# Low-rank experts of q, k and v: from all eight, gated, to the two chosen, fetched for each sample

## The edit

The weights V and U of q, k and v of all experts are no longer held in SBUF. For each group SP reads the indices of the chosen experts (two for each of four samples) into a register, one after the other, and starts two transfers for each: the V of q, k and v (128 partitions x 384 B) into v_sel, and U with the singular values (16 partitions x 3,084 B) into its 16 rows of u_sel. XV is then, for each of q, k, v, eight products of 128x32 weights with the 114 columns of one sample in fp32, each sample into its own 32 rows of one bank. Its operand x_plain is an fp32 copy of the transposed x that ACT makes in XT. VectorE spreads the result over the four samples' columns with factors w_sel that are zero off the sample's own rows; these come from a second small transpose in G. In the lists, G part 1 goes from the third quarter to the second, and XV part 2 to the head of the next iteration. The fp32r high and low parts of V are no longer made.

```diff
 # MIXTURE_ORDER, pe
-        ("AV", 0, 0), ("S", 0, 1), ("OV", -1), ("QK", 1, 0), ...
+        ("AV", 0, 0), ("S", 0, 1), ("XV", 1, 2), ("OV", -1), ("QK", 1, 0), ...
-        ("AV", 0, 1), ("S", 0, 2), ("QK", 1, 2), ("G", 2, 0), ("TN", 0, 1), ("OUT", 0, 0), ("M", 0, 3),
+        ("AV", 0, 1), ("S", 0, 2), ("QK", 1, 2), ("G", 2, 0), ("TN", 0, 1), ("G", 2, 1), ("OUT", 0, 0), ("M", 0, 3),
-        ("AV", 0, 2), ("S", 0, 3), ("G", 2, 1), ("V", 1, 0), ("TN", 0, 2), ("OUT", 0, 1), ("M", 1, 0),
+        ("AV", 0, 2), ("S", 0, 3), ("V", 1, 0), ("TN", 0, 2), ("OUT", 0, 1), ("M", 1, 0),
-        ("AV", 0, 3), ("S", 1, 0), ("G", 2, 2), ("XV", 2, 0), ("TN", 0, 3), ("OUT", 0, 2), ("M", 1, 1),
-        ("OM", -1, 3), ("XV", 2, 1), ("XV", 2, 2), ("MT", 1, 1), ("TC", 0, 3),
+        ("AV", 0, 3), ("G", 2, 2), ("S", 1, 0), ("XV", 2, 0), ("TN", 0, 3), ("OUT", 0, 2), ("M", 1, 1), ("XV", 2, 1),
+        ("OM", -1, 3), ("TC", 0, 3), ("MT", 1, 1),
 # XV on TensorE
-                    products = []
+                        x_ready.wait(pe, g, KC - 1)
+                        v_selected.wait(pe, g, 2 * G - 1)
                     for kc in range(KC):
-                        at = (slice(None), kc)
-                        products += split_products("vT_" + PROJ[n], at, g % 2, at, True)
-                    accumulate(ps[:, 0:GT], *products).then_inc(xv_filled.sem, 1)
+                        for s in range(G):
+                            rows = v_sel[:, 2 * s:2 * s + 2].rearrange("p i (r c) -> p (i r) c", r=R)
+                            mm = nc.tensor.matmul(ps[2 * R * s:2 * R * (s + 1), 0:T],
+                                                  rows[:, :, n * KC + kc], x_plain[:, kc, s * T:(s + 1) * T],
+                                                  start=kc == 0, stop=kc == KC - 1, skip_group_check=True)
+                    mm.then_inc(xv_filled.sem, 1)
 # XT on ScalarE
+                        if is_mixture(g):
+                            xv_filled.wait(act, g - 1, 2)
+                            nc.scalar.activation(x_plain[:, kc], ring("XT", g, kc)[:, 0:GT], ACT.Copy
+                                                 ).then_inc(x_ready.sem, 1)
 # G on VectorE, last part
-                        for i in range(4):
-                            nc.vector.tensor_scalar(cT[:, i, span(g)], ps[:, 0:G], col("svals", i), None,
-                                                    ALU.mult).then_inc(cT_ready.sem, 1)
+                        nc.vector.tensor_scalar(cT[:, 3, span(g)], ps[:, 0:G], col("svals", 3), None,
+                                                ALU.mult).then_inc(cT_ready.sem, 1)
+                        u_selected.wait(dve, g, 2 * G - 1)
+                        xvs_ready.wait(dve, g - 1, 2)
+                        for i in range(3):
+                            nc.vector.tensor_scalar(w_sel[:, i], ps[:, G:2 * G], u_sel[g % 2][:, 3 * D + i:3 * D + i + 1],
+                                                    None, ALU.mult).then_inc(cT_ready.sem, 1)
 # SP
+                def select(g):
+                    top_ready.wait(sp, g, 1)
+                    xv_filled.wait(sp, g - 1, 2)
+                    v_filled.wait(sp, g - 2, 1)
+                    for s in range(G):
+                        for i in range(2):
+                            chosen = sp.value_load(topi[s:s + 1, i:i + 1], min_val=0, max_val=E - 1)
+                            at = slice((2 * s + i) * R, (2 * s + i + 1) * R)
+                            sp.dma_start(v_sel[:, 2 * s + i], A["v_sel"][chosen]).then_inc(v_selected.sem, 16)
+                            sp.dma_start(u_sel[g % 2][at], A["u_sel"][chosen]).then_inc(u_selected.sem, 16)
+
+                for g in range(NG, NG + 3):
+                    select(g)
                 for g in range(NG, LAST):
+                    if g + 3 <= LAST:
+                        select(g + 3)
                     res_ready.wait(sp, g, G - 1)
```

More of the change, by code:

```diff
@@ L50 @@
 NCOLS = 22
-MIXES, RESTS = 8, 7
+MIXES, RESTS = 5, 4
+SEL = G * 2 * R
+VSEL, USEL = 3 * KC * R, 3 * D + 3
 ROWS = ("bproj", "g2", "b2", "ob")
@@ L197 @@
     pe=(
-        ("AV", 0, 0), ("S", 0, 1), ("OV", -1), ("QK", 1, 0), ("TN", 0, 0), ("M", 0, 2), ("OM", -1, 0), ("QK", 1, 1),
+        ("AV", 0, 0), ("S", 0, 1), ("XV", 1, 2), ("OV", -1), ("QK", 1, 0), ("TN", 0, 0), ("M", 0, 2), ("OM", -1, 0), ("QK", 1, 1),
         ("MT", 0, 2), ("TC", 0, 0),
@@ L306, in layer_event @@
             return LayerEvent(sem(f"{name}_lin"), sem(f"{name}_mix"), per_group)
-        hid, ident, upper, lower, plain, u_w = (k[n] for n in ("hid", "ident", "upper", "lower", "plain", "uT"))
+        hid, ident, upper, lower, plain, v_sel = (k[n] for n in ("hid", "ident", "upper", "lower", "plain", "v_sel"))
         wraw, wg, xvo_high, xvo_low, gwide, cT = (
@@ L324, in network @@
         two = sb("two", [128, PCH, 2])
[L325 to L328, removed]
+        with ExitStack() as first:
+            wsum, ybias, yt, *z = (first.enter_context(nc.sbuf_tensor(name, [128, D], F32))
+                                   for name in ("wsum", "ybias", "yt", "z0", "z1"))
+        x_plain = sb("x_plain", [128, KC, GT])
+        w_sel = sb("w_sel", [128, 3, G])
+        gown = sb("gown", [G, G, 2, R])
+        sb("z_rest", [128, 5 * D - KC * GT - 3 * G - SEL])
+        u_sel = [sb(f"u_sel{p}", [SEL, USEL]) for p in range(2)]
         pstat = sb("pstat", [128, BLOCKS, 2, 6])
@@ L443, in network @@
         h1_ready, lg_filled = mixture_event("h1_ready"), mixture_event("lg_filled")
-        top_ready, gate = mixture_event("top_ready", 2), mixture_event("gate", 9)
+        top_ready, gate = mixture_event("top_ready", 2), mixture_event("gate", 10)
         gexp_ready = mixture_event("gexp_ready")
@@ L454, in network @@
         mpart = mixture_event("mpart", 2 * G)
+        v_selected, u_selected = mixture_event("v_selected", 2 * G, 16), mixture_event("u_selected", 2 * G, 16)
+        x_ready = mixture_event("x_ready", KC)
         w_loaded, cols_loaded, rows_loaded = sem("w_loaded"), sem("cols_loaded"), sem("rows_loaded")
@@ L562, in QK @@
                             pe.wait_ge(lin_lower, 3)
+                        if g == NG:
+                            pe.wait_ge(w_lower, 3)
                     cols = slice(cc * 128, (cc + 1) * 128)
@@ L570, in QK @@
                             xvs_ready.wait(pe, g, tensor)
-                        products.append((u_w[name][:, cols], xvs[tensor][:]))
+                        products.append((u_sel[g % 2][:, tensor * D + cc * 128:tensor * D + (cc + 1) * 128], xvs[tensor][:]))
                     accumulate(ps[:, 0:GT], *products).then_inc(qk_filled.sem, 1)
@@ L587, in V @@
                         cols = slice((2 * n + i) * T, (2 * n + i + 1) * T)
-                        mm = accumulate(ps[0:T, i * D:(i + 1) * D], (xvs[2][:, cols], u_w["v"][:]), first=False, shared=True)
+                        mm = accumulate(ps[0:T, i * D:(i + 1) * D], (xvs[2][:, cols], u_sel[g % 2][:, 2 * D:3 * D]), first=False, shared=True)
                     mm.then_inc(v_filled.sem, 1)
@@ L646, in G_ @@
                         ps = next_a(("G", g, n, 0), cT_ready, g, 3)
-                        gate.wait(pe, g, 8)
-                        nc.tensor.transpose(ps[:, 0:G], gwide[:].rearrange("p e r -> p (e r)"), ident[0:G, 0:G]
+                        gate.wait(pe, g, 9)
+                        nc.tensor.transpose(ps[:, 0:G], gwide[:].rearrange("p e r -> p (e r)"), ident[0:G, 0:G])
+                        nc.tensor.transpose(ps[:, G:2 * G], gown[:].rearrange("p s k r -> p (s k r)"), ident[0:G, 0:G]
                                             ).then_inc(gt_filled.sem, 1)
@@ L652, in XV @@
                     ps = next_a(("XV", g, n, 0), xvs_ready, g, n)
[L653 to L656, removed]
                     if n == 0:
-                        low_ready.wait(pe, g, KC - 1)
-                    products = []
+                        x_ready.wait(pe, g, KC - 1)
+                        v_selected.wait(pe, g, 2 * G - 1)
                     for kc in range(KC):
-                        at = (slice(None), kc)
-                        products += split_products("vT_" + PROJ[n], at, g % 2, at, True)
-                    accumulate(ps[:, 0:GT], *products).then_inc(xv_filled.sem, 1)
+                        for s in range(G):
[4 more added lines that the diff above has]
+                    mm.then_inc(xv_filled.sem, 1)
                 def AV(g, s):
@@ L908, in store_last_image, with rest_landed @@
                         act.dma_start(out[b, first:last], hid[TXT + first:TXT + last, b]).then_inc(stored, 16)
-                def split_vT():
-                    split("vT_", "qkv")
+                def rest_landed():
                     act.wait_ge(rest_loaded, 16 * RESTS)
@@ L930, in _ @@
                 run("act", dict(XT=XT, QK=QK, V=V, SX=SX, G=G_, AV=AV, TC=TC, LNX=LNX, TE=TE, ET=ET, EX=EX,
-                                SPLIT=SPLIT), {2: split_mT, 3: split_vT, 6: split_o})
```

(39 more changed lines are left out.)

## What the kernel has to compute

```python
def _svd_moe(x, Wm, U, S, V, b, idx, gates):
    main = jnp.einsum('bsd,od->bso', x, Wm)
    Ug, Sg, Vg = (U[idx], S[idx], V[idx])
    xv = jnp.einsum('bsd,bkrd->bksr', x, Vg)
    xvs = xv * Sg[:, :, None, :]
    eo = jnp.einsum('bksr,bkor->bkso', xvs, Ug)
    expert = jnp.einsum('bkso,bk->bso', eo, gates)
    return main + expert + b
...
pooled = hidden_states.mean(axis=1)
h = jax.nn.relu(pooled @ gw1.T + gb1)
logits = h @ gw2.T + gb2
top_vals, top_idx = jax.lax.top_k(logits, TOPK)
gates = jax.nn.softmax(top_vals, axis=-1)
q = _svd_moe(hidden_states, qWm, qU, qS, qV, qb, top_idx, gates) * SCALE
k = _svd_moe(hidden_states, kWm, kU, kS, kV, kb, top_idx, gates)
v = _svd_moe(hidden_states, vWm, vU, vS, vV, vb, top_idx, gates)
```

## Where the time went without the edit

| | before |
|---|---|
| median of 3 runs | 592.28 us (591.86 to 592.6) |
| profiled execution, its own time | 592.84 us |
| its span | 589.9 us |
| TensorE (PE) busy | 558.9 us, 95% |
| VectorE (DVE) busy | 421.5 us, 71% |
| ScalarE (ACT) busy | 257.7 us, 44% |
| GpSimd (POOL) busy | 243.0 us, 41% |
| chain of waits, share of PE | 83% |

### Profiler output for the unedited kernel

How to read it: one execution, slowest core, us unless ns; L and a number is a source line. 1 busy time by engine, 2 the same in 40 slices (tenths; PEclk the granted TensorE clock), 3 DMA queues, 4 the chain that set the end, 5 groups by cost and what they waited for, 6 DMA issues and landing times.

```text
span 589.9 us, 14579 instructions
## 1 busy us (share of the span) xinstructions
PE 558.9 (95%) x6022; PEld 441.0 (75%) x6022; DVE 421.5 (71%) x1045; ACT 257.7 (44%) x511; POOL 243.0 (41%) x278
## 2 busy tenths in 40 slices
PE   6789999999999999999999999999999999999797
PEld 2567777888877878776677787787887877787576
DVE  7768899898887788666567576485576676674764
ACT  2354446265463553413544435435345444425242
POOL 6375437143270534354544543433525335417000
PEclk9889999999999999999999999999999999999999
DMA  8340622000000000000000001000010010010012
GB/s 307 109 157 2 188 105 74 1 11 11 1 11 2 1 2 1 2 1 2 2 2 1 3 1 33 2 30 5 2 34 1 2 33 1 1 33 2 2 34 64
DMA packets 10605, 18.81 MB, mean 32 GB/s; under 512 B 1902, under 2 KB 7966, under 8 KB 10541
## 3 DMA queue, kind: packets, MB, share of 16 engines
q1 hardware_dynamic: 9819, 17.80, 9.0%
q0 software_dynamic: 672, 0.05, 0.2%
q10 hardware_dynamic: 50, 0.04, 0.0%
HBM read 12.94 MB, written 3.74 MB: 28 GB/s over the span
## 4 chain that ended last, share of the span: by engine, by line
PE 83%; DVE 11%; ACT 3%; DMA 1%; issue 1%; SPq 0%; POOL 0%; DVEq 0%; ACTq 0%
PE psA L540 38%; PE psS L597 14%; PE psO L540 9%; PE psO L676 9%; PE psN L687 5%; DVE mtop L974 4%; PE psN L697 2%; PE psS L615 2%; PE psA L550 2%; PE psA L631 1%; DVE mrow L980 1%; DMA hid<-z 1%; DVE probs L966 1%; DVE stat L946 1%; DMA wraw<-in_w_proj 1%
## 5 line engine op out<-in xcount | busy, mean ns | idle before, releaser
L1253 POOL TENSOR_SCALAR q_half<-q_full,parity 128x456 f32<-128x456 f32 x62 | 90.2, 1465 | 101.2 <-ACT q_full L821 86.0
L974 DVE TENSOR_REDUCE mtop<-psS 114x8 f32<-114x912 f32 x64 | 67.9, 1102 | 9.5 <-PE psS L597 9.4
L966 DVE TENSOR_TENSOR probs<-psS,mask 114x912 f32<-114x912 f32 x64 | 67.7, 1101 | 7.7 <-PE psS L597 7.7
L597 PE MATMUL psS<-q_half,k_full 32*114 32x228 f32 x1024 | 64.0, 361 | 1.1 <-DVE probs L966 0.7
L841 ACT ACTIVATE probs<-psS 114x912 f32<-114x912 f32 x64 | 56.1, 930 | 20.4 <-PE psS L597 20.4
L676 PE MATMUL psO<-probs,v_ext 114*32 114x114 f32 x2048 | 63.2, 264 | 0.0
L1253 POOL TENSOR_SCALAR k_half<-k_full,parity 128x456 f32<-128x456 f32 x32 | 45.2, 1423 | 39.6 <-ACT k_full L821 39.6
L676 PEld LDWEIGHTS psO<-probs,v_ext 114*32 114x32 f32 x2048 | 47.5, 109 | 13.1 <-issue 6.9
L855 ACT ACTIVATE avT<-psO 128x456 f32<-128x456 f32 x64 | 35.3, 552 | 49.6 <-PE psO L676 48.2
L1245 POOL TENSOR_TENSOR rstd<-ve,nhalf 114x4 f32<-114x4 f32 x16 | 16.7, 1045 | 96.7 <-DVE mneg L953 67.1
L597 PEld LDWEIGHTS psS<-q_half,k_full 32*114 32x114 f32 x1024 | 45.8, 172 | 7.9 <-issue 4.1
(11 more groups left out here) (258 smaller groups left out, 1392.8 us busy)
## 6 DMA issues: line engine op xcount, KB each, us to landing
xin<-in_xin SPq DMA_DIRECT2D x9, 896.0 KB, 5.9
out<-hid SPq DMA_DIRECT2D x7, 308.0 KB
hid<-z SPq DMA_DIRECT2D x9, 128.0 KB, 2.7
out<-hid SPq DMA_DIRECT2D x7, 144.0 KB
wraw<-in_w_proj SPq DMA_DIRECT2D x2, 384.0 KB, 3.6
rows<-in_rows SPq DMA_DIRECT2D x1, 512.0 KB, 5.9
gath<-in_coeff,idx POOLq DMA_INDIRECT x20, 3.6
out<-hid SPq DMA_DIRECT2D x4, 77.0 KB
```

The costliest lines, as they stand in the source:

```text
L597: mm = nc.tensor.matmul(psS[0:T, r, 2 * cc * T:2 * (cc + 1) * T].rearrange("p (a t) -> p a t", a=2), full[stays][g % 2][rows, cc, cols], h ...
L966: nc.vector.tensor_tensor(of_pair(probs[s % 2], p), pair(p), mask[:].unsqueeze(1).unsqueeze(1).broadcast_to([T, 2, SLOTS, T]), ALU.mult).t ...
L974: nc.vector.tensor_reduce(mtop[s][:, 2 * p:2 * p + 2], pair(p), AX.X, ALU.max).then_inc(max_done.sem, 1)
L1253: ins = nc.gpsimd.tensor_scalar(half[tensor][g % 2][:, cc, par], full[tensor][g % 2][:, cc], parity[:, par:par + 1], None, ALU.mult)
```

## Measured

Slower: a run takes 3.3% more time than it did.

The changed kernel takes 610.94 us (median of 4 runs, 610.8 to 615.34) against 592.44 us for the kernel before on the same chip: 1.0331 times as long, 95% interval 1.0306 to 1.0355, or 18.5 us slower. The profiled execution spans 609.1 us against 589.9.

A forecast was written before the change was run, and what follows sets the result against it. TensorE was taken as the bound: 23 us saved, less 6.6 and 9.4 us lost to the late fetch and 1 us for other engines, net about 6 us. Forecast 582 us, 8 times in 10 between 568 and 606.

The forecast's parts named there:

- Work taken from TensorE shortens the kernel one for one: Where the change acts, TensorE, busy 39.50 of 40 us, is the bound; less work saves equal time unless a wait appears.
- the gain of 23 us: Saving forecast from TensorE's shorter XV: 2.9 us from each of 8 groups, before any new waits are subtracted.
- The size of what is taken from TensorE: In XV, per group: 3.7 us of old products replaced by 24 narrow ones at 0.8 us, so 2.9 us go.
- The length of the fetch: From indices to landed experts 16.2 us: eight reads with arithmetic at 0.8 us, sixteen issues at 0.432, a landing of 2.9.
- The room for it: From indices to XV: 15.1 us in softmax iterations, TensorE waiting about 1.1; some 11.5 in two linear ones, waiting about 4.7.
- VectorE's changed operands fit into idle time: These, ScalarE's two more copies and GpSimd's extra step fit into idle time, costing perhaps 1 us in the whole kernel.
- The other side: Slower, chance 0.29: index reads with arithmetic of 1.6 us make the time about 637 us; 1.2 us, some 611.

## Looking back

### Why the prediction was wrong

The measured cause first. The changed kernel is 18.5 us slower because the fetch of the chosen experts lands after it is needed, and because VectorE, in a list that it works off in order, was made to wait for it ahead of work that was ready. (An iteration is one pass through the lists; the first two that hold the new XV prepare groups 8 and 9 beside the linear attention, the later ones run beside the softmax attention.) Nothing is won against this, because the products taken from TensorE lay beside a chain over ScalarE and VectorE of the same length. The place in question is the last part of G, the step that turns the gate into the factors for XV's result; the change put it ahead of LN and of the next group's scores. Four kernels separate the two causes: changed 610.9 us; with fixed experts fetched in time 596.7; with the last part of G moved back behind LN and the scores in VectorE's list 598.4; with both 592.2, against 592.5 before. So the late fetch costs 14.2 us with the new place and 6.1 with the old one, and the new place costs 12.6 us with the late fetch and 4.5 without. These costs contain what TensorE's lower clock adds after its waits.

- **"Work taken from TensorE shortens the kernel one for one."** This step failed, and it alone makes the gain of 23 us vanish. The busy share, 39.50 of 40 us, was taken as proof. The kernel before with three of six products left out of every XV, 14.9 us less for TensorE, took 591.7 us against 592.0, and its iterations in the softmax attention stayed at 40.77 us from the fourth on. In the quarter that holds XV, VectorE's list (context, LN, gate factors, XV's result, context, maxima of 2.1 us, rows, output, XV's second result) is as long as TensorE's: in the kernel before both were done at 396.1 us, and a transpose of TensorE needs both. A 95% busy engine tells that little was waiting, not that it would not wait if it had less to do.
- **The size of what is taken from TensorE.** It was put at 2.9 us a group, with 24 narrow products at the rate of "32 products" in attention that take 0.99 us. That reading of the row is wrong: the profile has two rows for each such fp32 product, so the 32 rows are 16 products of the kernel, and 24 cost 1.4 us at their rate and not 0.8. One XV of eight products takes 0.56 us, three of them 1.7, and the small second transpose comes on top; TensorE's busy time fell by 2.05 us in 40. By the step above even this was worth nothing.
- **The length of the fetch.** Forecast 16.2 us; in the first iteration it took 15.8, from the indices at 225.0 to the first XV at 240.8. The split was off, the sum was not: a read of an index takes 0.27 us and an issue 0.33, but address arithmetic and gaps bring a read with its two issues to 1.62 us, and landing takes 1.8 to 1.9 us, not 2.9.
- **The room for it.** Forecast 11.5 us in the linear iterations; the scores ahead of XV ended at 235.4 in the first, so it was 10.4, and TensorE's own wait was 5.4 us against the 4.7 foretold; in the second it was 0.5. In the softmax iterations its direct wait was 0.7 us in the first of them and 0.3 at most later, against 1.1: TensorE reached XV 15.6 us after the indices (393.6 to 409.2) and not 15.1. All in all the forecast set 16.0 us for waiting, and the late fetch was measured at 14.2. That they are close is luck, as the forecast spread the loss over all iterations and had TensorE's direct wait alone in it.
- **"VectorE's changed operands fit into idle time."** This is the second step that failed: only TensorE's wait for V was priced, and nothing for VectorE's wait for U, which the change puts ahead of LN. VectorE waited 13.1 us for U in the whole kernel, 6.7 of them in the first iteration. LN (the normalising of a later group), the masking of the linear scores and ctxt, the context that TensorE has to transpose, came late behind it. Moving that one entry back gave 12.6 us.
- **The clock.** No term was set for it. It fell to 0.5, the 1.2 GHz level, after TensorE had stood in the first three iterations that hold the new XV, and the 32 rows of one attention step took up to 1.75 us instead of 0.99. With unread products put into the waits the clock stayed at 1.00 there, and these three iterations became 4.4 us shorter together although the products held TensorE some 5 us longer than the fetch in the first; the whole kernel took 609.6 us, as the clock fell to 0.66 in two later iterations. How much of the 18.5 us the clock makes up is not shown beyond that. The Trainium skill, in TensorE: Matmul & The Clock Gate, Part 1, names just two rates, half and full, and lets the activity of the array choose; the trace agrees, with 0.50 and 1.00 in its 5 us stretches, and values between where the clock can have changed within one.
- **The other side.** The sentence against the forecast had the right kind, a fetch too slow for its room, with the wrong trigger: it wanted reads of 1.2 to 1.6 us. A read with its arithmetic took 0.96 us (1.62 less two issues of 0.33), and a fetch of the likeliest length was enough. That its time for 1.2 us, some 611, is the measured one is chance.

### What to carry to other kernels

Before pricing work taken from the busiest engine, follow the other engines through the same quarter of the iteration: if one of them works without a gap up to the next handover, the gain is the difference of the two lengths and not the work. A step that waits for a transfer of uncertain arrival belongs in an in-order list behind everything that is ready; here one entry was worth 12.6 us. And when the index that starts a chain of small transfers comes late, count reads, address arithmetic and issues one after the other, and compare with the shortest iteration that has to hold them, not the usual one. Before a rate is taken from a row with a count, check the count against the kernel's own loops: here a row of 32 stood for 16 products. And a short wait of TensorE can cost more than itself: in three iterations of the runs above TensorE's clock was 0.66 in the 5 us stretch behind a wait of 1.6 to 2 us, and these iterations were about 2 us longer than their neighbours. It does not always come: behind another wait, of 2.5 us, the clock stayed at 1.00.

### What the runs showed of the hardware

- A read of one index from SBUF into a register of SP takes 272 to 277 ns (longest 476), less than one issue (332 ns, median). The Trainium skill, in DMA: Bandwidth & Descriptors, Latency and other measured facts, gives about 600 ns as the floor of a tensor_load; the TENSOR_LOAD here is shorter, and the measurement decides. The instructions of tile topi after:

```profile
L1442 SPq TENSOR_LOAD <-topi x64: 272/277/476, 225.1 to 529.5; - x64
```

- Single issues of SP take up to 1.38 us where their neighbours take 0.33. One falls into the first fetch and makes it 1.05 us longer. The SP timeline after:

```profile
227.72 0.34 SPq L1444 DMA_DIRECT2D v_sel<-in_v_sel  x1
228.24 1.38 SPq L1445 DMA_DIRECT2D u_sel<-in_u_sel  x1
```

- A product of two fp32 operands is two rows of the profile: 192 products of XV in the kernel are 384 rows, 1,024 of attention are 2,048.
- Eight fp32 products with 32 columns of weights into four column parts of a bank take 0.56 us by themselves, 70 ns each, while 16 such products in a row in attention take 0.92 us, 58 ns each (407.02 to 407.94). The weights of the first lie 24 bytes apart; whether it is that, the 128 rows or the shorter run was not tried.
